# Splitting a convolution by columns, and reordering VectorE's reads of a shared PSUM bank

**Trace summary.** The page is one execution under the profiler, slowest core; times in us unless marked ns, Lnnn a source line. Parts: engine busy times, 40 slices in busy tenths (PEclk is TensorE's granted clock), DMA queues, the critical chain, the costliest instruction groups (busy, mean ns, idle before and its releaser), DMA issues. The chain is left out here.

```text
span 439.8 us, 19446 instructions; the slowest of 8 cores (426.3 to 439.8 us)
## 1 busy us (share of the span) xinstructions
PE 330.7 (75%) x8816; PEld 186.7 (42%) x8816; DVE 241.4 (55%) x532; ACT 197.1 (45%) x335; POOL 36.7 (8%) x60
## 2 busy tenths in 40 slices
PE   0585697979998988877989989898998876767100
PEld 0133242534333344443655646565655644444000
DVE  1142563736576564443867768586776863440281
ACT  1030140311420421654496876759677675471080
POOL 4000000000000102010111111111111110000000
PEclk9988897887888888566899999899999995998655
DMA  8999999999300132302314233221420013300047
GB/s 213 310 328 316 310 323 315 317 323 303 122 3 10 34 96 68 98 18 58 84 34 108 52 75 78 65 75 33 105 59 7 20 28 93 75 5 3 7 124 257
DMA packets 29750, 54.40 MB, mean 124 GB/s; under 512 B 13360, under 2 KB 15920, under 8 KB 29568
## 3 DMA queue, kind: packets, MB, share of 16 engines
q1 hardware_dynamic: 29168, 53.07, 41.8%
q10 hardware_dynamic: 432, 0.37, 0.2%
q0 software_dynamic: 96, 0.20, 0.2%
HBM read 40.71 MB, written 5.96 MB: 106 GB/s over the span
## 5 line engine op out<-in xcount | busy, mean ns | idle before, releaser
L1152 DVE SCALAR_TENSOR_TENSOR hats<-ps_py,hats 128x504 f32<-128x504 f32 (+1 forms) x160 | 90.9, 630 | 78.1 <-ACT hats L890 72.2
L1014 PE MATMUL ps_taps<-hats,xt 32*32 32x84 f32 (+5 forms) x5760 | 100.9, 322 | 13.1 <-ACT samples L897 7.0
L1014 PEld LDWEIGHTS ps_taps<-hats,xt 32*32 32x32 f32 x5760 | 85.5, 107 | 30.6 <-issue 21.5
L897 ACT ACTIVATE samples<-ps_taps 128x672 f32<-128x672 f32 (+1 forms) x80 | 53.7, 683 | 54.0 <-PE ps_taps L1014 53.3
L878 ACT ACTIVATE dist<-ps_px,neg 128x504 f32<-128x504 f32 (+1 forms) x80 | 51.5, 644 | 36.4 <-PE ps_px L982 33.9
L394 PE MATMUL ps_y<-xr,w_in 128*32 128x480 f32 x256 | 41.1, 732 | 15.1 <-DMA xr<-in_x 13.7
L890 ACT ACTIVATE hats<-dist,one 128x504 f32<-128x504 f32 (+1 forms) x80 | 50.3, 684 | 1.6 <-ACT dist L878 1.2
L864 POOL TENSOR_TENSOR xt<-xt 128x224 f32<-128x224 f32 x40 | 29.0, 728 | 193.8 <-DVE xt L1112 182.8
L527 DVE BATCH_NORM_STATS2 y2stat<-ps_y 128x6 f32<-128x480 f32 x32 | 20.8, 658 | 31.8 <-PE ps_y L394 31.6
L982 PE MATMUL ps_px<-rows,selb 32*128 32x504 bf16 (+1 forms) x80 | 30.9, 386 | 4.4 <-ACTq L883 3.6
L326 ACT ACTIVATE xd<-ps_y 128x256 f32<-128x256 f32 x16 | 6.2, 385 | 61.8 <-PE ps_y L403 61.8
(11 more groups left out here) (198 smaller groups left out, 358.5 us busy)
## 6 DMA issues: line engine op xcount, KB each, us to landing
xr<-in_x SPq DMA_DIRECT2D x16, 1920.0 KB, 21.1
shared<-xd SPq DMA_DIRECT2D x93, 66.0 KB, 2.0
out<-hh SPq DMA_DIRECT2D x16, 256.0 KB, 4.1
xres<-in_xown SPq DMA_DIRECT2D x10, 256.0 KB, 4.1
offset_rows<-parts SPq DMA_DIRECT2D x32, 54.0 KB
others<-in_patches SPq DMA_DIRECT2D x1, 1536.0 KB, 18.1
shared<-in_xown SPq DMA_DIRECT2D x6, 256.0 KB, 4.2
rows<-offset_rows SPq DMA_DIRECT2D x32, 35.4 KB
```

The costliest lines, as they stand in the source:

```text
L897: nc.scalar.activation(samples[:, 2 * pair:2 * pair + 2, :, first:first + p], ps_s[:, 2 * pair:2 * pair + 2, 0:WROWS * K * p].rearrange("p ...
L1014: mm = nc.tensor.matmul(ps_s[IC * j:IC * j + IC, g, lo * p:(hi + 1) * p], xt[own, row, t, part], taps[n][own, 2 * lo + r + 1:2 * hi + r + ...
L1152: nc.vector.scalar_tensor_tensor(hats_of(u)[:, m, own], ps_py[:, half, 0:n], 0.0, hats_of(u)[:, 0, own], towards, ALU.mult).then_inc(tilt_ ...
```

**Starting point.**

| | before |
|---|---|
| median of 3 runs | 443.83 us |
| profiled execution, its own time | 441.54 us |
| span of its slowest core (core 0) | 439.8 us |
| spans of the 8 cores | 426.3 to 439.8 us |
| TensorE busy (matmul) | 330.7 us, 75% |
| VectorE busy | 241.4 us, 55% |
| ScalarE busy | 197.1 us, 45% |
| TensorE, mean granted clock, core 0 | 0.848 |

**Task.**

```python
x1 = x.at[:, :, 96:, 96:].set(out_patches[-1])   # four attention layers on one 32x32 patch (phase 1)
xd = relu(group_norm(conv1x1(x1, w1), g1, b1))   # 128 -> 32 channels
offset = conv3x3(xd, w_off)                      # 18 channels: (dy, dx) for each of 9 taps
# deform_conv: for each tap k and pixel, py = y + ky + dy, px = x + kx + dx,
# a bilinear sample of xd at (py, px), then a sum over channels and taps
sampled = bilinear(xd, py, px)
out1 = einsum('bckhw,ock->bohw', sampled, w_def)
out = relu(group_norm(conv1x1(out1 + xd, w3), g3, b3)) + x1
```

**Change tried.** On TensorE, the convolution of every window but the last, at the end of the fifth strip, is made in three pieces. First come output rows 0 and 1 without the columns of the fifth strip (112 of 128 columns), ahead of the wait for that strip's eviction; behind the wait come rows 2 and 3 whole, and then the 16 left columns of rows 0 and 1. That is 24 matmuls more per window. On VectorE, at the fourth strip, the first stage of splitting the offsets of window w+2 (the add that reads `ps_side`, and the reduction that then frees it) is put ahead of the tilts of unit u+2 instead of behind them.

```diff
+        EARLY_ROWS = 2
...
                     if i == STRIPS - 1 and w < LAST:
+                        need(side_drained, side_number("conv", w) - 1)
+                        convolve(w, range(EARLY_ROWS), 0, FIRST_X[i])
                         need(evicted, PAIRS * (u + 1))
-                        need(side_drained, side_number("conv", w) - 1)
-                        convolve(w, range(WROWS)).then_inc(side_filled, 1)
+                        convolve(w, range(EARLY_ROWS, WROWS))
+                        convolve(w, range(EARLY_ROWS), FIRST_X[i], W).then_inc(side_filled, 1)
                     if u + 3 < UNITS:
                         positions_x(u + 3, 0)
...
                     elif i == 4 and w + 2 <= LAST:
                         split(w + 2, 2)
                         split(w + 2, 3)
+                    if i == 3 and w + 2 <= LAST:
+                        split(w + 2, 0)
                     if u + 2 < UNITS:
                         tilts(u + 2)
                     if i == 3 and w + 2 <= LAST:
-                        split(w + 2, 0)
                         split(w + 2, 1)
```

**Predicted.** TensorE, almost back to back, was taken to set the pace: 6 windows x 1.2 us = 7.2 us, less 0.3 us gained in the window before the last and some 1 us absorbed, gave 5.9 us more, 449.7 us (446 to 453).

**Outcome.** Run time went up by 12.2%.

The kernel after takes 496.46 us (median of 10 runs, 490.27 to 502.29), against 442.13 us for the kernel before in the same comparison: a ratio of 1.1217, 95% interval 1.1117 to 1.1318, or 54 us more. The profiled execution took 498.57 us, its slowest core 496.8 us. The mean granted clock of its cores, 0.80 to 0.86, is low even for this kernel (in its fastest run all cores had 0.85 or more), so in what follows its waits are read before its durations.

The account below looks back on a forecast made before the run.

Parts of the forecast that it names:

- the price of the split: On TensorE, the convolution's 24 additional matmuls per window cost 0.3 us, a little shortened ones already taken off.
- the row that it was scaled from: Profile row of 16-column matmuls on TensorE, 0.46 us for 33, from which 24 were priced at 0.33 us.
- The late tilts: VectorE tilts until about 264.45 instead of 262.62; y positions wait, and the convolution starts 0.9 us later, at 264.9.
- the price of that wait: Convolution 0.9 us later in each of six windows; with 0.3 us for added matmuls, 1.2 us per window.
- The convolution's early piece saves nothing: At the delayed convolution start, both evictions (done at 263.74) and the bank are long ready, so no time is saved.
- the 0.3 us that it was to gain: Window before the last, with no offsets left and a 0.58 us wait for ScalarE, gains 0.3 us.
- The way to a faster kernel: ScalarE's hats come after the offsets, VectorE empties the bank in idle time, tilts stay punctual: 439.2 us; faster, chance 0.07.
- seven waits of 0.96 us: In the faster case, each of seven windows saves about 0.96 - 0.3 us ahead of the convolution.
- The 1 us said to be absorbed: Some 1 us of the added delay disappears into waits on ScalarE later in each window's strips.

**Why the prediction had the side right and the size wrong.**

The change was forecast to cost 6 us (449.7 us, 446 to 453) and cost 54 us (496.46 us against 442.13 us). The main cause of the 54 us is that the split made TensorE's loop too long to be held, so that its instructions were fetched again in every pass after the first: the split alone cost 46 us. The forecast's own mechanism, tilts that VectorE makes later, is real, but it is the small part. The step that failed is the price of the split: 0.3 us a window for its matmuls, and nothing for what it does to the loop that they stand in.

- **What was missed, and is the main cause: the length of TensorE's loop.** The sum priced the 24 additional calls per window by their time on the array, 0.3 us. The convolution does take 3.08 us in place of 2.83 at full clock, but the count behind the 0.3 us was off, and it came right by luck: the row that it was scaled from counts two matmuls for each f32 call, so 24 calls are 48 of its matmuls, 0.67 us at that row's rate. And the sum didn't ask what the calls are as instructions. They lengthen one pass of the loop from 1,755 instructions to 1,850, across 7 x 256 = 1,792, and TensorE then fetches its loop anew at every jump back: 83 instruction packets in place of 38, which is 9 for each of 5 jumps, and 5.6 to 6.1 us of standing still at the jump, with further stops of 1.0 to 1.9 us at some of the 256-instruction blocks behind it. The step from one window's convolution to the next went from 25.9 us to 36.8. The split alone, without VectorE's new order, cost 46 us. The kernel before with nothing added but small repeated matmuls lost nothing with 1,787 instructions in the loop (431.67 us against 435.05), and lost 21 us with 1,803 and 58 us with 1,851. With both halves of the change in a loop of 1,778 instructions (a smaller early piece) the kernel was 9.3 us over before.
- **The late tilts: right in kind and place.** The forecast said that reading the offsets first delays the tilts, that the y positions wait for them, and that the convolution starts 0.9 us later. With VectorE's new order alone, the convolution came 0.74 us later behind the offsets, 4.22 us in place of 3.48.
- **But the price of that wait was set too low.** It was taken as 0.9 us a window, some 5 us in all; the new order alone cost 10.8 us (445.84 us against 435.05, interval 7.0 to 13.5 us). The wait is 1.51 us of idle time on TensorE, all of it in one piece ahead of the convolution. Behind it the granted clock fell in 4 of 6 windows (0.63 over the stretch of one such convolution, which lies between full speed, 2.4 GHz, and half, 1.2 GHz), and the convolution took 4.49 us in place of 2.83. The mean step between windows rose from 25.9 us to 27.5 us, 8.1 us over the five steps and so most of the 10.8. Slow convolutions come with the late tilts and with nothing else that was tried: on 8 cores they are 28 of 48 with the new order alone and 18 of 48 with both halves in a short loop, and none before or with the split alone. That it is this idle piece, and not something else about the order, that lets the clock fall is argued from where it stands and not shown. The Trainium skill, "TensorE: Matmul & The Clock Gate", section "HAM oscillation", describes a clock that falls again and again behind waits in a loop; the trace agrees in that.
- **The convolution's early piece saves nothing: right.** In the windows with offsets to make, both evictions and the bank were ready by the time the y positions let the convolution start. Even with the split alone, the early piece waited 0.7 to 0.9 us for the same reduction on VectorE, in four of the loop's six windows. In the window without offsets the kernel after has no wait ahead of the convolution, where before it was 0.58 us, but the convolution took 4.79 us there in place of 3.87, so the 0.3 us that it was to gain is not seen.
- **The way to a faster kernel didn't occur.** It was that VectorE could read the offsets while it waits for ScalarE's hats, and it needed the hats to come later than the offsets. With VectorE's new order alone, it waited 3.34 us for the offsets, in the window from 281 us on, and then made the tilts without a wait for the hats. The 439.2 us given for this way also counted seven waits of 0.96 us, where the seventh was 0.58 us in the trace of before.
- **The 1 us said to be absorbed** by waits later in the windows' strips is seen nowhere. With the new order alone, the steps in which the clock held grew by the whole delay (26.2 us in place of 25.45), and the others by more.

The fetching could have been suspected from the trace of before. Its TensorE stops for "issue" in straight code behind the loop (1.14 us ahead of one convolution row near 402 us), while in the loop's passes, from 212 to 342 us, no wait of its matmuls that the waits view lists ends so. That difference suggests that the loop was running from instructions that TensorE already held, and so that the room for them is something a change can overrun.

The Trainium skill, "Runtime: NRT & Kernel Launch", section "Instruction fetch mechanics", says that TensorE holds 128 KiB of instructions, 2048, and refills them in blocks of 16 KiB, 256 instructions. The trace agrees on the block: 16.4 KB in each additional packet, and 256 instructions from stop to stop. A loop of 1,803 instructions is shorter than those 2048, and it was fetched anew all the same and lost 21 us. The same section says that crossing a block is mostly hidden; here some crossings while the loop is fetched anew do show 0.7 us or less, and others 1.0 to 1.9 us.

What stays open: why one block less than the eight can be used. That the sequencer reads one block ahead, past the loop's end, and so drops the loop's first, would fit the 9 packets per jump for a loop that touches 8 blocks, but it is argued and not shown. Nor is it shown why a loop that reaches only 11 instructions into its eighth block was fetched anew at only two of the five jumps on six cores and at one on the other two, or why the kernel before, padded to the length of the split kernel's loop, lost 12 us more than the split.

**What to carry to other kernels.**

Before work is added to a hardware loop, count its instructions on that engine, not only their time: an f32 matmul call is four, and the step here, at 7 x 256 in a loop whose head stands at the start of a block, was worth 25 us for 16 instructions. In a profile, read the packets of the instruction queue and the "issue" waits at the loop's first line; if both grow, the loop is being fetched anew. And an idle piece moved to stand right ahead of a dense group of matmuls can cost more than its own length, as the clock may fall behind it: 1.5 us of waiting was followed by 1.7 us of slower convolution.

**What the runs showed of the hardware that was not expected.**

- A TensorE loop of 1,787 instructions ran six passes with no instruction fetched again (38 packets, as with 1,755); 1,803 brought 18 packets on six cores and 9 on two, and 1,851 brought 45.
- A refetched pass is not only a stop at the jump: 5.6 to 6.1 us there, and a further 1.0 to 1.9 us at about three of the seven following 256-instruction steps. The steps between convolutions went from 25.9 us to 35.1 us ((378.47 - 202.96) / 5) with the split alone.
- TensorE's granted clock fell behind a single idle piece of 1.51 us in 4 of 6 windows of the slowest core, and held in the other 2, in one and the same run with VectorE's new order alone.
- The kernel before was slightly faster with 8 useless matmuls of 16 columns ahead of each convolution, ratio 0.995 (0.9918 to 0.9982). The cause was not looked for.
